# Where TensorE turns a new pair of samples within a step: ahead of the experts' first-layer block, or behind it

### What is the reference?

```python
x = x + deform_conv(ln_c(x), weight, bias, offset_w, offset_b)   # 9 taps, bilinear: 4 corners each
t = to_tokens(x)                                                 # 16384 tokens of 256
n = ln_t(t)
probs = softmax(n @ router_w.T)                                  # top 2, renormalised -> combine
out = n
for e in range(8):
    h = gelu(n @ w1[e] + b1[e])                                  # exact GELU
    out = out + combine[:, e:e+1] * (h @ w2[e] + b2[e])
x = from_tokens(t + out)
```

### What does the change do?

Within a step of TensorE's phase B, `transpose_pair` moves from ahead of the two calls of `before_conv` to behind them. Every call stays as it is, and the programs of the other engines are the same.

```diff
                 for m in range(PAIRS):
                     if prev and m == A_STAT + 4:
                         low_tokens(i - 1)
-                    if samp_:
-                        transpose_pair(i, m, first)
                     if tail:
                         before_conv(i - 2, m + PAIRS)
                     if prev:
                         before_conv(i - 1, m)
+                    if samp_:
+                        transpose_pair(i, m, first)
                     if samp_ and m >= 1:
                         conv_pair(i, m - 1, first)
                     elif prev and m == 0:
```

### Where does the old version spend its time?

One profiled execution on the slowest core, in us unless ns is written; L12 is line 12 of the kernel. 1 busy time (PEld: TensorE's weight loads), 2 busy tenths in 40 slices (PEclk: granted clock), 3 DMA queues, 4 the chain that ended last, 5 costly groups with the idle time before them and its releaser, 6 DMA issues.

```text
span 3117.1 us, 73604 instructions
## 1 busy us (share of the span) xinstructions
PE 3006.4 (96%) x22880; PEld 2798.6 (90%) x22880; DVE 2775.7 (89%) x7881; ACT 2097.4 (67%) x3882; POOL 1544.4 (50%) x1166
## 2 busy tenths in 40 slices
PE   6995899999999999999999999999999999999998
PEld 6995799999999999999999999999999999999997
DVE  5786999999999999999999999999999999999984
ACT  6663667666776766766776766676667676667664
POOL 0003655555555555555555556555555555555540
PEclk9997899999999999999999999999999999999999
DMA  8886866777767677777777677777777767767740
GB/s 253 240 234 212 299 227 227 231 238 230 231 232 230 225 235 226 227 231 237 230 231 232 229 233 230 225 229 231 238 231 231 228 230 232 233 222 229 237 162 14
DMA packets 247924, 702.90 MB, mean 225 GB/s; under 512 B 41387, under 2 KB 74947, under 8 KB 247499
## 3 DMA queue, kind: packets, MB, share of 16 engines
q0 software_dynamic: 165888, 604.05, 59.6%
q1 hardware_dynamic: 81995, 98.33, 10.5%
HBM read 647.41 MB, written 54.87 MB: 225 GB/s over the span
## 4 chain that ended last, share of the span: by engine, by line
PE 75%; DVE 12%; issue 6%; SPq 3%; ACT 2%; DMA 2%; DVEq 0%; ACTq 0%
PE ps L958 22%; PE ps L973 20%; PE ps L989 18%; PE ps L930 9%; DVE samp L696 5%; DVE moe L725 3%; PE ps L1030 2%; SPq L264 2%; DMA sets<-xc 1%; DVE sT_lo L702 1%; DVE h_lo L714 1%; PE ps L1042 1%; PE ps L883 1%; PE ps L943 1%; ACT moe L453 1%
## 5 line engine op out<-in xcount | busy, mean ns | idle before, releaser
L355 POOL DMA_INDIRECT work<-table,set_a x576 | 734.9, 1276 | 902.3 <-DVE samp L696 547.6
L355 POOL DMA_INDIRECT work<-table,set_b x576 | 807.1, 1401 | 566.9 <-DVE samp L696 440.0
L958 PE MATMUL ps<-cw,sT_hi 128*128 128x256 f32 x4608 | 871.5, 286 | 0.0
L537 ACT ACTIVATE sT_hi<-ps 128x512 fp32r<-128x512 f32 x576 | 343.8, 597 | 751.3 <-PE ps L930 751.2
L958 PEld LDWEIGHTS ps<-cw,sT_hi 128*128 128x128 f32 x4608 | 742.3, 190 | 40.4 <-DVE sT_lo L702 1.8
L973 PE MATMUL ps<-tnT_hi,big 128*128 128x512 f32 x2048 | 768.6, 416 | 1.8 <-ACT moe L500 1.8
L989 PE MATMUL ps<-big,h_hi 128*128 128x256 f32 x4096 | 746.5, 280 | 6.0 <-DVE moe L725 5.9
L696 DVE SCALAR_TENSOR_TENSOR samp<-work,set_a,samp 128x256 f32<-128x256 f32 x1728 | 718.8, 478 | 13.9 <-ACT samp L441 10.6
L696 DVE SCALAR_TENSOR_TENSOR samp<-work,set_b,samp 128x256 f32<-128x256 f32 x1728 | 719.0, 479 | 3.1 <-ACT samp L441 1.6
L958 PE MATMUL ps<-cw,sT_lo 128*128 128x256 f32 x2304 | 653.5, 284 | 0.0
L989 PEld LDWEIGHTS ps<-big,h_hi 128*128 128x128 f32 x4096 | 634.0, 188 | 13.1 <-issue 5.4
(11 more groups left out here) (115 smaller groups left out, 3317.8 us busy)
## 6 DMA issues: line engine op xcount, KB each, us to landing
table<-work SPq DMA_DIRECT2D x128, 256.0 KB, 4.3
work<-in_x SPq DMA_DIRECT2D x32, 512.0 KB, 4.9
xc<-in_x SPq DMA_DIRECT2D x32, 512.0 KB, 4.4
out<-moe SPq DMA_DIRECT2D x64, 256.0 KB, 2.8
work<-table,set_a POOLq DMA_INDIRECT x576, 5.2
work<-table,set_b POOLq DMA_INDIRECT x576, 5.7
moe<-in_w SPq DMA_DIRECT2D x2, 2048.0 KB, 8.8
sets<-xc SPq DMA_DIRECT2D x32, 90.0 KB, 4.1
```

Of the source, the lines that this page charges most:

```text
L355: pool.indirect_dma_start(out=work[:, n % SLOTS, :], out_offset=None, in_=table_flat, in_offset=bass.IndirectOffsetOnAxis(ap=set_sb[n // H ...
L537: act.activation(sT_hi[:, m % 2, :, :, :].rearrange("p q k n -> p (q k n)"), bank(m % 2), ACT.Copy).then_inc(s_shi, 1)
L958: ins = pe.matmul(ps[:, 2 + j // 2, (j % 2) * C:(j % 2 + 1) * C], h[:, m % 2, q, k, :], cw[:, t, k, part * C:(part + 1) * C], start=False, ...
```

### What were the times without the change?

| | |
|---|---|
| median of 3 runs (lowest to highest) | 3118.83 us (3113.01 to 3120.53) |
| the profiled execution's own time | 3118.87 us |
| its span in the profile | 3117.1 us |
| busy: TensorE, VectorE, ScalarE, GpSimd | 96%, 89%, 67%, 50% |
| TensorE busy in 1000 to 2900 us | 1886.05 of 1900 us, granted clock 1.00 |
| chain that ended last, by engine | PE 75%, DVE 12%, issue 6% |
| PE's waits in 400 to 2900 us | 18.4 us in 29 waits, all for DVE's samples (L696) |

### What was predicted before the run?

TensorE was taken as the bound, with VectorE nearly as full. 1.4 + 0.9 = 2.3 us in some 30 groups gave 69 us on 3118.8: likeliest 3187 us, range 3148 to 3212.

### Faster or slower?

Run time went up by 2.9%.

With the turn behind the first-layer block the kernel takes 3207.88 us (median of 5 runs, 3205.02 to 3208.96); the kernel before takes 3114.84 us (5 runs). The ratio over all runs is 1.0292, with a 95% interval of 1.0281 to 1.0303; the medians are 93 us apart. The profiled execution of the changed kernel took 3208.91 us, its span is 3207.1 us, 90.0 us longer than that of before.

The account below looks back on a forecast made before the run.

Parts of the forecast that it names:

- The first place: Step 7 to 8: GELUs 1.40 us later, block 0.44 earlier, about 0.35 slack; TensorE waits about 1.4 us.
- The second place: Steps 0 to 4: step 0's late copy delays evacuation and VectorE's run; at step 4 about 0.9 us more.
- The other steps: Steps outside the two places lacking slack: they keep about 1 us between GELU and block.
- The sum: Whole kernel: 1.4 + 0.9 = 2.3 us in each of some 30 groups, 69 us on 3118.8.
- The way to the other side: Step 4: shifts covered, 0.63 us wait gone 29 times, 18 us: 3100 us; faster by over 0.3%: 0.07.

### Why the prediction held, and where it missed

The main cause of the 93 us is the order of ScalarE's program: it copies the turned pair ahead of the step's two GELUs, so a pair turned 1.40 us later made the GELUs late, and TensorE waited for them. That is shown by moving only the GELUs ahead of the copy in the changed kernel (in steps 7 and 8 so also ahead of a staging copy of 0.59 us): 3115.49 us against 3207.88 us, and 3114.62 us for the kernel before beside it. The same edit alone, without the late turn, changed nothing (3113.83 us).

**The first place, a wait of 1.4 us of TensorE at step 8 for the GELUs of step 7: right in place and nearly in size.** TensorE waited 1.45 us there, and the stretch from step 5 to step 8 grew by 1.63 us. (The prediction's own terms, 1.40 + 0.44 - 0.35, give 1.49.) With the old order put back in steps 6 and 7 only, the kernel took 3147.69 us and this wait went. What the prediction had wrong is where the delay starts: it took it from the late copy of step 7. With step 7 alone put back TensorE still waited 1.15 us; the late turn of step 6 had already pushed GELUs, first corner, the exponential's table load and the exponential, which ScalarE runs without a gap. The size came out all the same, as the turn of step 6 is late by the same 1.40 us: the copies of steps 6 and 7 start 4.27 us apart in the kernel before and 4.33 us after.

**The second place, 0.9 us at steps 0 to 4: right in size, half right in path.** It measured 0.85 us, and with the old order put back in steps 0 to 4 only, the kernel took 3178.15 us and the group's time outside the first place returned to 67.76 us. The prediction led it through a late evacuation into VectorE's run, and the evacuation did come 0.87 us later (VectorE idle 2.23 us instead of 1.36). But what ended last was ScalarE's own run from the copy of step 2. Both delays are real: with step 2 alone put back, the one through VectorE held TensorE up instead, and the kernel took 3220.63 us.

**The other steps, "about 1 us between GELU and block": no wait, but less slack at two.** TensorE waits for GELUs at step 8 alone. In the group read above the GELUs end 0.88 us or more before the block that needs them at steps 10 to 17 and 0 to 2, but 0.63 us before it at step 9 and 0.44 us at step 7.

**The sum, 2.3 us in some 30 groups, 69 us: 24 us short.** The 2.48 us of most groups make 72 us in 29 of them. The missing term is TensorE's clock, which the prediction put at nothing: in 9 of 29 groups the granted clock fell to half for about 3 us, each time behind the wait at step 8, 1.6 us each, 14 us together; some 4 us lie outside these groups. That 3207.88 us still lies inside the range, 4 us below its upper end, is luck as far as the clock goes. In the runs the fall goes with that wait: the kernels with 1.45 us of it had 6 to 12 such groups, those with 1.15 us or none had not one.

**The way to the other side, 18 us won because the old 0.63 us wait for samples goes: its size was wrong.** With the GELUs moved in the changed kernel, both of ScalarE's shifts were covered and that wait at step 4 went, yet a group took 86.82 us against 86.81. The wait was the end of VectorE's run from the evacuation at step 1; in that kernel's chain of waits the same run goes on to the pair of step 5 and ends there, in a wait of 0.17 us. What the group won up to step 5 it lost behind it: the stretch from step 5 to step 8 took 19.70 us instead of 18.99, the rest 67.12 instead of 67.82. So covering that one wait gave nothing here.

The rule behind the sum, that an engine's work comes in the order of its program, is also one of the Trainium skill: "PSUM — Partial Sum Buffer", Engine vs sequencer instructions, says that the queues of ScalarE, VectorE and GpSimd are strictly first in, first out. The trace of the changed kernel agrees: the first-layer blocks whose GELUs ScalarE ran in steps 6 and 7 had both ended by 1544.33 us, and it came to the second one's at 1551.53, behind the work ahead of them in its program.

### What carries over to other kernels?

When an instruction is moved on the bound engine, follow what other engines have queued behind their use of its result: the cost sits there, not at the result itself. Count the slack at the steps where such a queue also holds a table load or a staging copy, and follow the queue back further than one step. A repair may be free on the other engine: the moved turn cost 93 us with ScalarE's old order and nothing measurable with its GELUs first (3115.49 against 3114.62 us).

### What did the runs show of the hardware?

The granted clock of TensorE fell in the changed kernel although the engine was busy for 86.7 of a group's 89.3 us. It did so 1.1 to 1.5 us after a wait of 1.45 us had ended, to 0.50, and came back some 3 us later, in only 9 of 29 groups with the same wait; why in these wasn't tried. With the old order put back in steps 0 to 4 the same wait was followed by such a fall in 6 groups, there 0.1 to 0.4 us after its end. The matmuls show it too: behind the wait, from the first convolution matmul to the low-part matmul that follows the twelve, it was 2.40 us in a slow group (1823.26 to 1825.66, part of it at full clock again) and 1.52 us in another (1554.70 to 1556.22). Half of full speed is 1.2 of 2.4 GHz, the two levels that the Trainium skill gives ("TensorE: Matmul & The Clock Gate", What's actually happening); the trace's 0.50 and 1.00 agree.

A switch of ScalarE's table cost its load and no more: 1.28 us, with the GELU starting 0.01 us behind it (1550.24 + 1.28 to 1551.53). The Trainium skill ("ScalarE: Activation LUTs", What ACT_TABLE_LOAD costs) adds a drain of 1.38 us to a load of 1.283 us; the load agrees, and in these timelines no such drain stands on either side of it.
